# Zeros in 48 small transfers, the last sums inverted as columns, the last group normalised on VectorE

## The chip, the cores and the metric

One core of a Trainium2 chip runs the whole program in one launch. The metric is the device time of one execution in microseconds (us), lower is better. Five engines work side by side: TensorE (PE, with its weight loads as PEld), VectorE (DVE), ScalarE (ACT), GpSimd (POOL) and SyncE (SP, which here issues nearly all transfers). Each runs its own instructions in the order in which they are written, and they wait for one another by semaphores that are placed by hand.

## The reference

x holds 2048 tokens of 128 values. Three residual steps follow one another, each on a layer norm of x:

```python
def ffn(x):                      # hidden 512, gelu exact, 8 experts, top 2, 2 shared experts
    shared = mean over 2 shared experts of (gelu(x @ sW1 + sb1) @ sW2 + sb2)
    vals, idx = top_k(x @ rW + rb, 2)
    w = softmax(vals) placed at idx
    return shared + sum over experts of w * (gelu(x @ W1 + b1) @ W2 + b2)
def attention(x):                # 16 heads of 64, causal
    k, v = halves of (x @ w_kv_down) @ w_kv_up;  q = x @ w_q
    return softmax(q k^T / 8, causal) v @ w_out
x = x + 0.5 * ffn(norm(x));  x = x + attention(norm(x));  x = x + 0.5 * ffn(norm(x))
```

## The kernel before

**Stages.** By the trace the first FFN takes until about 190 us, the projections until about 255, attention until about 1290, the second FFN until the end. Attention runs over 8 pairs of heads (`pair_body(p)`, p = 0 to 7). Each pair has 8 units, four groups of 512 queries for each of its two heads. While TensorE makes the scores and weighs the values of a unit, ScalarE takes exponentials and VectorE splits the probabilities into a high and a low part (`w_hi`, `w_lo`, line 1420), so that products of rounded parts keep full precision; keys and queries are kept as `k_rows`, `q_rows` and their counterparts `k_cross`, `q_cross`, for head A and head B of a pair.

**The inverse of a unit.** The weighing leaves a row of 512 sums in `raw`. `spread_inverse(p, u)` on SyncE waits until that row is copied out, sends it to 64 partitions (`sums`, 2 KB, line 543), waits for VectorE's reciprocal on 64x8 (`invert`, line 1380), sends the inverses to a row in memory (line 545) and from there broadcast to 64 partitions (line 548), where VectorE multiplies (`normalise`). VectorE's instructions around line 1380 belong to the units that follow, so a late sum holds up the splitting of their probabilities, and TensorE after it.

**SyncE in a pair.** In order: clear rows, load the next pair's weights, the inverse of the last unit of the pair before and of unit 0, `wo_pair`, `duplicate("B")` (two transfers of 512 KB, lines 521 and 522), in pairs 1 to 6 `fill_regions(p - 1)`, the inverses of units 1 and 2, a pair of short rows, units 3 and 4, `duplicate("A")`, units 5 and 6, short rows. `fill_regions` writes zeros to `x_regions` in memory, the pages into which the second FFN scatters its tokens by expert; GpSimd's first scatter there (`scatter_group(0)`) waits for all of them.

**The start of the second FFN.** Its shared experts are units u = 0 to 7 of 4 hidden tiles ht each, on TensorE `first_layer(u)` and `second_layer(u)`. `late_groups(u, ht)` on VectorE puts what is left of attention and of the routing between the splits of the hidden tiles: the last attention unit's inverse (`last_inverse`, one row of 512 on one partition), spread by TensorE (`spread_last`) and multiplied (`last_normalise`), the last group of 512 tokens returned to the residual (`return_group(3)`), its layer norm (`stats`, `apply`), the turned rows split (`split_xnT`), its experts chosen (`choose_first`, `choose_second`), its tokens placed (`place_group`), and the list of work units with their pages (`first_units`, `units_places`). GpSimd's `apply_group` normalises rows, `turn_group` on TensorE turns them. Then GpSimd scatters the rows (`scatter_group`), and the routed units i follow, 128x3 rows each: SyncE's `load_units(f)` brings their weights (`load_weights`, 1 MB for a unit, into `w_hi` and `w_lo` in turn) and rows (`load_rows`, into three slots `xs`), TensorE turns the rows (`turn_rows`) and VectorE splits them (line 1141).

Of the kernel before, what the change touches and what calls it, by code (L numbers as in the profile page):

```python
# [48 lines left out]
def macaron_kernel(nc, x, w_kv_down, w_kv_up, w_q, w_out, rW, rb, W1, b1, W2, b2, sW1, sb1, sW2, sb2, out):  # L49
# [90 lines left out]
    with ExitStack() as ctx:  # L140
# [143 lines left out]
        ones_row = qk_stage[DH:DH + 1, 1, BANK:BANK + DH]  # L284
# [50 lines left out]
        ones_ready, last_spread = sem("ones_ready"), sem("last_spread")  # L335
# [60 lines left out]
        def _(sp):  # L396
# [56 lines left out]
            def load_units(f):  # L453
                if f == 0:
                    sp.wait_ge(placed, 3)
                    sp.wait_ge(b_saved, 16)
                else:
                    sp.wait_ge(units_placed, 1)
                for i in range(2):
                    load_weights(f, i)  # L460
                if f == 0:
                    for e in range(S + 4, S + 6):
                        save_split(e)
                sp.wait_ge(x_scattered, 16 * TOP * TILES * (f + 1))
                for i in range(XS):
                    load_rows(f, i)

                for i in range(2, ROUTED):
                    if i > XS and i + 1 < ROUTED:
                        load_rows(f, i + 1)  # L470
                    load_weights(f, i)
                    if i == XS:
                        load_rows(f, i)
                        load_rows(f, i + 1)
                    if f == 0 and 3 <= i < 5:
                        save_split(S + 3 + i)
# [61 lines left out]

            def spread_inverse(p, u):

                unit = UNITS * p + u
                sp.wait_ge(o_copied, unit + 1 + CR_O)
                sp.dma_start(sums[:, u % 2, :], raw[DH:DH + 1, u % 2, :]).then_inc(sums_spread, 16)
                sp.wait_ge(inverted, unit + 1)
                sp.dma_start(inv_row[u % 2].rearrange("(p c) -> p c", p=DH), inv_sums[:, u % 2, :])\
                  .then_inc(inv_gathered, 16)
                sp.wait_ge(inv_gathered, 16 * unit + 16)
                sp.dma_start(inv_place(unit), inv_row[u % 2:u % 2 + 1, :].broadcast_to([DH, BANK]))\
                  .then_inc(inv_spread, 16)

            def fill_regions(part):

                times = FILL_TIMES // (PAIRS - 2)
                if part == 0:
                    sp.wait_ge(constant_parts, 5)
                rows = x_regions.rearrange("r c -> (r c)").rearrange("(p n k) -> p n k", p=FILL_ROWS, k=FILL_COLS)
                sp.dma_start(rows[:, part * times:(part + 1) * times, :],
                             k_rows["B"][2:2 + FILL_ROWS, 0:FILL_COLS].bitcast(F32).rearrange("p (o k) -> p o k", o=1)
                             .broadcast_to([FILL_ROWS, times, FILL_COLS])).then_inc(regions_filled, 16)

            def pair_body(p, first=False, last=False):
# [12 lines left out]
                if isinstance(p, int) and 1 <= p < PAIRS - 1:  # L574
                    fill_regions(p - 1)
# [31 lines left out]
        def _(pool):  # L607
# [107 lines left out]
            def scatter_group(g, k):  # L715
                if g == 0:
                    pool.wait_ge(regions_filled, 16 * (PAIRS - 2))
# [83 lines left out]
            apply_group(3)  # L801
# [170 lines left out]
        def _(dve):  # L972
# [63 lines left out]
            def last_inverse():  # L1036

                dve.wait_ge(o_copied, UNITS * PAIRS + CR_O)
                dve.reciprocal(raw[DH:DH + 1, 1, :], raw[DH:DH + 1, 1, :]).then_inc(inverted, 1)
# [6 lines left out]
            def late_groups(u, ht):  # L1046
# [4 lines left out]
                if (u, ht) == (0, 2):  # L1051
                    last_normalise()
                if (u, ht) == (1, 0):
                    return_group(GROUPS - 1)
                    dve.wait_ge(returned, GROUPS)
                    stats(2, 3)
                if (u, ht) == (1, 3):
                    split_xnT(1, 2)
                if (u, ht) == (2, 2):
                    split_xnT(1, 3)  # L1060
                if (u, ht) == (2, 3):
                    choose_first(LATE)
                if (u, ht) == (3, 1):
                    choose_second(LATE)
                if (u, ht) == (4, 0):
                    place_group(LATE, 0)
                if (u, ht) == (4, 1):
                    place_group(LATE, 1)
                if (u, ht) == (4, 3):
                    first_units(1)  # L1070
                if (u, ht) == (5, 1):
                    units_places(1)
# [398 lines left out]
            def route_group(n):  # L1471

                g = group_behind(n, STATS_LAG)
                if g is not None:
                    dve.wait_ge(returned, g + 1)
                    stats(2, g)
                    if g == 0:
                        dve.memset(ones_row, 1.0).then_inc(ones_ready, 1)
# [33 lines left out]
        def _(pe):  # L1512
# [56 lines left out]
            def spread_last():  # L1569

                pe.wait_ge(inverted, UNITS * PAIRS)
                pe.wait_ge(ones_ready, 1)
                pe.matmul(bank[6][0:DH, :], ones_row, raw[DH:DH + 1, 1, :], start=True, stop=True).then_inc(last_spread, 1)
# [20 lines left out]
            def ffn(f):  # L1594
# [106 lines left out]
                for u in range(SHARED):  # L1701
# [3 lines left out]
                    if f:  # L1705

                        if u == 0:
                            spread_last()
# [3 lines left out]
                        if u == 2:  # L1712
                            gate_group(2)
                            gate_group(3)
                    if u:
# [3 lines left out]
                    if f and u == 3:  # L1719
                        count_group(LATE)  # L1720
# [230 lines left out]
```

## Time and profile before

| what | value |
|---|---|
| time, median of 3 runs | 1470.12 us (1470.0 to 1471.19) |
| the profiled execution, its own time | 1473.32 us |
| its span, first to last instruction | 1471.2 us |
| mean granted TensorE clock, as a share of full speed | 0.944 |
| busy share of the span: PE, PEld, DVE, ACT, POOL | 88%, 63%, 77%, 69%, 29% |

The profiled execution is one run with the profiler on; its time is the span and 2.1 us around it. Busy time is that of instructions in work, so an engine that waits for a semaphore is idle. A row of a timeline gives the start, the duration, the engine (SPq is the queue that SyncE issues), the line of the code, the operation, what is written and read, and in brackets how long the engine was idle just before and what released it.

### The profile page before, as it was taken

How to read it: one execution, taken by the hardware profiler on the slowest of the kernel's cores; microseconds unless marked ns; L12 is line 12 of the kernel's file. 1: busy time of each engine (PE TensorE's matmuls, PEld its weight loads, DVE VectorE, ACT ScalarE, POOL GpSimd, SP SyncE). 2: the span in 40 equal slices, each digit the busy share in tenths (PEclk: the TensorE clock that was granted, in tenths of full speed). 3: DMA queues.
4: the chain of work that ended last, by engine and by line, in shares of the span. 5: the costliest groups of instructions: out<-in, count | busy, mean ns of one | idle time of the engine just before them, and what ended most of it. 6: DMA issues, size and time to landing. Idle time of an engine off the chain costs nothing.

```text
span 1471.2 us, 21258 instructions
## 1 busy us (share of the span) xinstructions
PE 1294.2 (88%) x6286; PEld 933.2 (63%) x6286; DVE 1128.2 (77%) x2530; ACT 1015.4 (69%) x2104; POOL 426.7 (29%) x428
## 2 busy tenths in 40 slices
PE   6979848999889979997997999799979999888993
PEld 5779725666556646655664665466556666566992
DVE  7867666879777867987696788779876897777674
ACT  4868623787758758685866778586857778566881
POOL 5735635220302112030203022020302020555463
PEclk9999966999989989998999999899989999999997
DMA  9888421101211030103103010301121010205783
GB/s 303 288 291 290 145 63 35 39 9 40 63 33 41 11 85 9 37 21 79 38 10 86 9 41 14 82 9 41 44 52 37 9 42 13 78 17 169 240 289 90
DMA packets 80882, 120.93 MB, mean 82 GB/s; under 512 B 24793, under 2 KB 62867, under 8 KB 72562
## 3 DMA queue, kind: packets, MB, share of 16 engines
q1 hardware_dynamic: 75264, 111.13, 26.3%
q0 software_dynamic: 5504, 8.45, 1.7%
q8 instruction: 50, 0.82, 0.2%
q14 instruction: 64, 0.52, 0.1%
HBM read 68.01 MB, written 36.07 MB: 71 GB/s over the span
## 4 chain that ended last, share of the span: by engine, by line
PE 61%; DVE 10%; DMA 8%; ACT 8%; issue 7%; POOL 4%; SPq 3%; POOLq 0%; DVEq 0%; ACTq 0%
PE bank L1855 7%; PE bank L1785 7%; PE bank L1857 7%; PE bank L1856 6%; PE bank L1832 6%; PE bank L1833 6%; DMA sums<-raw 5%; PE bank L1758 4%; PE bank L1763 2%; DVE w_hi L1420 2%; POOL x_sorted L697 2%; ACT w_hi L941 2%; PE bank L1869 2%; PE bank L1647 2%; PE bank L1648 2%
## 5 line engine op out<-in xcount | busy, mean ns | idle before, releaser
L939 ACT ACTIVATE hbuf<-bank 128x512 f32<-128x512 f32 (+3 forms) x640 | 343.0, 536 | 279.8 <-PE bank L1833 106.7
L1420 DVE TENSOR_TENSOR w_hi<-hbuf,w_hi 128x512 fp32r<-128x512 f32 (+3 forms) x640 | 419.2, 656 | 100.9 <-ACT w_hi L941 53.7
L941 ACT ACTIVATE w_hi<-bank 128x512 fp32r<-128x512 f32 (+3 forms) x640 | 340.1, 531 | 0.0
L1357 DVE TENSOR_REDUCE max_part<-bank 128x1 f32<-128x512 f32 x384 | 261.0, 684 | 27.4 <-PE bank L1785 23.5
L1855 PE MATMUL bank<-w_hi,w_lo 128*65 128x512 f32 (+1 forms) x320 | 130.5, 408 | 62.3 <-DVE w_hi L1420 61.2
L1354 DVE CUSTOM_DVE_ANT_0 bank<-bank,mask_qk 128x128 f32<-128x128 f32 (+3 forms) x256 | 125.3, 493 | 34.5 <-PE bank L1785 34.0
L766 POOL TENSOR_TENSOR k_cross_B<-qk_stage,k_rows_B 64x512 fp32r<-64x512 f32 x32 | 42.0, 1313 | 376.6 <-ACT k_rows_B L890 376.5
L766 POOL TENSOR_TENSOR xnT_lo<-qk_stage,w_lo 64x512 fp32r<-64x512 f32 x32 | 40.9, 1279 | 362.4 <-ACT qk_stage L898 362.1
L1785 PE MATMUL bank<-w_lo,w_hi 65*128 65x512 f32 (+2 forms) x320 | 139.3, 450 | 1.5 <-DVE max_part L1357 1.0
L729 POOL DMA_INDIRECT y_parts<-xn,row_u x108 | 107.6, 996 | 102.4 <-DVE xn L1125 77.8
L1832 PE MATMUL bank<-w_hi,w_lo 67*128 67x512 f32 (+1 forms) x320 | 127.7, 399 | 9.8 <-ACT w_hi L941 6.3
L1855 PE MATMUL bank<-w_hi,v_B 128*65 128x512 f32 (+1 forms) x320 | 122.3, 382 | 10.0 <-DVE w_hi L1420 9.8
L1832 PE MATMUL bank<-q_rows_B,k_rows_B 128*128 128x512 f32 (+1 forms) x320 | 127.1, 397 | 2.2 <-ACT w_hi L941 1.8
L1785 PE MATMUL bank<-k_rows_B,q_rows_B 128*128 128x512 f32 (+2 forms) x320 | 125.6, 392 | 1.0
L1833 PE MATMUL bank<-xnT_hi,xnT_lo 128*128 128x512 f32 (+1 forms) x320 | 120.1, 375 | 0.0
L1857 PE MATMUL bank<-w_hi,w_lo 128*65 128x512 f32 (+1 forms) x320 | 118.5, 370 | 0.0
L1856 PE MATMUL bank<-w_hi,w_lo 128*65 128x512 f32 (+1 forms) x320 | 118.4, 370 | 0.0
L1833 PE MATMUL bank<-q_cross_B,k_cross_B 128*128 128x512 f32 (+1 forms) x320 | 117.2, 366 | 0.0
L1857 PE MATMUL bank<-w_hi,v_B 128*65 128x512 f32 (+1 forms) x320 | 115.6, 361 | 0.0
L1856 PE MATMUL bank<-w_hi,v_B 128*65 128x512 f32 (+1 forms) x320 | 115.1, 360 | 0.0
L1855 PEld LDWEIGHTS bank<-w_hi,w_lo 128*65 128x65 f32 x320 | 44.7, 140 | 101.8 <-DVE w_hi L1420 83.0
L870 ACT ACTIVATE hbuf<-bank,bias_cols 128x384 f32<-128x384 f32 x144 | 86.2, 599 | 23.5 <-PE bank L1649 17.6
(256 smaller groups left out, 2830.6 us busy)
## 6 DMA issues: line engine op xcount, KB each, us to landing
w_hi<-w_split SPq DMA_DIRECT2D x19, 1024.0 KB, 4.9
w_lo<-w_split SPq DMA_DIRECT2D x19, 1024.0 KB
x_regions<-k_rows_B SPq DMA_DIRECT2D x6, 1548.0 KB, 13.1
w_split<-split SPq DMA_DIRECT2D x6, 1024.0 KB, 5.1
qk_stage<-in_L_ffn_W SPq DMA_DIRECT2D x16, 256.0 KB, 6.7
qk_stage<-y_parts SPq DMA_DIRECT2D x16, 256.0 KB, 5.0
xnT_lo<-w_lo SPq DMA_DIRECT2D x8, 512.0 KB, 5.0
xnT_hi<-w_hi SPq DMA_DIRECT2D x8, 512.0 KB, 6.6
```

Of the source, the lines that this page charges most:

```text
L729: pool.indirect_dma_start(y_parts, bass.IndirectOffsetOnAxis(row_u[:, i, a:a + 1], 0), y_tok[i % Y_RING][:, a, :], None, bounds_check=TOP ...
L939: act.activation(prob[:, n % 2, 0:width], bank[n % 2][:, 0:width], ACT.Exp, scale=SCALE)
L941: act.activation(prob_hi[:, n % 4, 0:width], bank[n % 2][:, 0:width], ACT.Exp, scale=SCALE)\
L1354: dve.tensor_tensor_reduce(src, src, mask_qk[:, BANK - width:BANK], 1.0, -BIG, ALU.add, ALU.max, max_part[:, i, part:part + 1]).then_inc(m ...
L1357: dve.reduce_max(max_part[:, i, part:part + 1], src, axis=AX.X).then_inc(mx_read, 1)
L1420: dve.tensor_tensor(prob_lo[:, n % 2, 0:width], prob[:, n % 2, 0:width], prob_hi[:, n % 4, 0:width].bitcast(F32), ALU.subtract).then_inc(p ...
L1785: pe.matmul(dst[:, 0:width], q_rows[h][rows, i * P:(i + 1) * P], k_rows[h][rows, part * BANK:part * BANK + width], start=True, stop=True). ...
L1832: pe.matmul(dst[:, 0:width], k_rows[h][rows, keys], q_rows[h][rows, queries], start=True, stop=False)
L1833: ins = pe.matmul(dst[:, 0:width], k_cross[h][:, keys], q_cross[h][:, queries], start=False, stop=not diagonal)
L1855: pe.matmul(dst, hi, prob_hi[:, n % 4, cols], start=j == 0, stop=False)
L1856: pe.matmul(dst, lo, prob_hi[:, n % 4, cols], start=False, stop=False)
L1857: pe.matmul(dst, hi, prob_lo[:, n % 2, cols], start=False, stop=j == GQ * g + GQ - 1).then_inc(pv_mm, 1)
```

## The change

The diff has these parts. `fill_regions` becomes 48 transfers of 32 x 1548 elements (193.5 KB each) in place of six of 1548 KB, one at the head of `spread_inverse` for each of units 8 to 55 of the attention. The last unit's sums are turned into four columns of 128 by TensorE (`gather_last`), inverted there by VectorE, and spread by four matmuls; this and `last_normalise` now stand ahead of the first split, and `return_group(3)` one hidden tile earlier. The last group's layer norm is applied on VectorE (`apply(2, 3)`) and no longer on GpSimd, and the routing behind it moves some hidden tiles earlier. `load_units` issues the rows of routed units ahead of the weights of the unit before, in both FFNs.

```diff
-        ones_row = qk_stage[DH:DH + 1, 1, BANK:BANK + DH]
+        one = qk_stage[DH:DH + 1, 1, BANK:BANK + 1]
+        last_inv = qk_stage[:, 1, BANK + 1:BANK + 1 + GQ]
...
                 for i in range(2, ROUTED):
-                    if i > XS and i + 1 < ROUTED:
+                    if i + 1 < ROUTED:
                         load_rows(f, i + 1)
                     load_weights(f, i)
-                    if i == XS:
-                        load_rows(f, i)
-                        load_rows(f, i + 1)
...
+            def fill_regions(part):
+
+                if part == 0:
+                    sp.wait_ge(constant_parts, 5)
+                rows = x_regions.rearrange("r c -> (r c)").rearrange("(p n k) -> p n k", p=FILL_ROWS, k=FILL_COLS)
+                sp.dma_start(rows[:, part, :], k_rows["B"][2:2 + FILL_ROWS, 0:FILL_COLS].bitcast(F32))\
+                  .then_inc(regions_filled, 16)
+
             def spread_inverse(p, u):
 
                 unit = UNITS * p + u
+                if 0 <= unit - UNITS < FILL_TIMES:
+                    fill_regions(unit - UNITS)
                 sp.wait_ge(o_copied, unit + 1 + CR_O)
...
                 duplicate("B", 2 * p + 1)
-                if isinstance(p, int) and 1 <= p < PAIRS - 1:
-                    fill_regions(p - 1)
                 spread_inverse(p, 1)
...
-                    pool.wait_ge(regions_filled, 16 * (PAIRS - 2))
+                    pool.wait_ge(regions_filled, 16 * FILL_TIMES)
...
             rstd(2, 3)
-            apply_group(3)
...
-                dve.wait_ge(o_copied, UNITS * PAIRS + CR_O)
-                dve.reciprocal(raw[DH:DH + 1, 1, :], raw[DH:DH + 1, 1, :]).then_inc(inverted, 1)
+                dve.wait_ge(last_gathered, 1)
+                dve.reciprocal(last_inv, bank[6][:, 0:GQ]).then_inc(inverted, 1)
...
                 if (u, ht) == (0, 0):
                     last_inverse()
-                if (u, ht) == (0, 2):
                     last_normalise()
-                if (u, ht) == (1, 0):
+                if (u, ht) == (0, 3):
                     return_group(GROUPS - 1)
                     dve.wait_ge(returned, GROUPS)
                     stats(2, 3)
+                if (u, ht) == (1, 1):
+                    apply(2, 3)
                 if (u, ht) == (1, 3):
                     split_xnT(1, 2)
                 if (u, ht) == (2, 2):
                     split_xnT(1, 3)
-                if (u, ht) == (2, 3):
                     choose_first(LATE)
+                    choose_second(LATE)
                 if (u, ht) == (3, 1):
-                    choose_second(LATE)
+                    place_group(LATE, 0)
+                    place_group(LATE, 1)
                 if (u, ht) == (4, 0):
-                    place_group(LATE, 0)
-                if (u, ht) == (4, 1):
-                    place_group(LATE, 1)
-                if (u, ht) == (4, 3):
                     first_units(1)
-                if (u, ht) == (5, 1):
+                if (u, ht) == (4, 2):
                     units_places(1)
...
-                pe.matmul(bank[6][0:DH, :], ones_row, raw[DH:DH + 1, 1, :], start=True, stop=True).then_inc(last_spread, 1)
+                for t in range(GQ):
+                    ins = pe.matmul(bank[6][0:DH, t * P:(t + 1) * P], last_inv[:, t:t + 1].broadcast_to([P, DH]), ident[:],
+                                    start=True, stop=True)
+                ins.then_inc(last_spread, 1)
+
+            def gather_last():
+
+                pe.wait_ge(o_copied, UNITS * PAIRS + CR_O)
+                pe.wait_ge(ones_ready, 1)
+                for t in range(GQ):
+                    ins = pe.matmul(bank[6][:, t:t + 1], raw[DH:DH + 1, 1, t * P:(t + 1) * P], one, start=True, stop=True)
+                ins.then_inc(last_gathered, 1)
...
                         if u == 0:
+                            gather_last()
                             spread_last()
                             last_output()
...
+                        if u == 3:
+                            count_group(LATE)
                     if u:
                         second_layer(u - 1)
...
-                    if f and u == 3:
-                        count_group(LATE)
```

On SyncE in a pair (before, from `wo_pair` on; `gate` and `w_lo` are the places that the inverses are broadcast to):

```order
L572 DMA wo_pair<-in_L_attn_w_out 128x128
L521 DMA k_cross_B<-k_rows_B 64x2048
L522 DMA q_cross_B<-q_rows_B 64x2048
L557 DMA x_regions<-k_rows_B 32x8x1548
L543 DMA sums<-raw 64x1x8
L545 DMA inv_row<-inv_sums 64x8
L548 DMA gate<-inv_row 64x512
L543 DMA sums<-raw 64x1x8
```

and after the change:

```order
L570 DMA wo_pair<-in_L_attn_w_out 128x128
L519 DMA k_cross_B<-k_rows_B 64x2048
L520 DMA q_cross_B<-q_rows_B 64x2048
L542 DMA x_regions<-k_rows_B 32x1548
L551 DMA sums<-raw 64x1x8
L553 DMA inv_row<-inv_sums 64x8
L556 DMA gate<-inv_row 64x512
L542 DMA x_regions<-k_rows_B 32x1548
L551 DMA sums<-raw 64x1x8
```

One large transfer behind the duplicates has become one of an eighth of its size, and another stands ahead of the next unit's sums.

On SyncE in the second FFN, with the first routed units (`xnT` holds the slots of rows; the other rows load registers or bias columns). Before:

```order
L450 DMA xnT<-x_regions 128x3x129
...
L435 ISA
L435 DMA w_hi<-w_split 128x2048
...
L437 DMA bias_cols<-b_cols 128x5
...
L435 ISA
L435 DMA w_lo<-w_split 128x2048
...
L437 DMA bias_cols<-b_cols 128x5
L449 TENSOR_LOAD page_u
...
L450 ISA
L450 DMA xnT<-x_regions 128x3x129
```

and after the change:

```order
L451 DMA xnT<-x_regions 128x3x129
L450 TENSOR_LOAD page_u
...
L451 ISA
L451 DMA xnT<-x_regions 128x3x129
L435 TENSOR_LOAD expert_u
...
L436 ISA
L436 DMA w_hi<-w_split 128x2048
...
L438 DMA bias_cols<-b_cols 128x5
L450 TENSOR_LOAD page_u
...
L451 DMA xnT<-x_regions 128x3x129
```

The rows of a further unit now stand ahead of the weights, where two weight transfers stood ahead of them.

On VectorE at the end of attention and the first unit of the second FFN (`q_rows_B` and `k_rows_B` hold low parts of hidden tiles, `hbuf<-raw,bank` is `last_normalise`). Before:

```order
L993 TENSOR_SCALAR stat<-mean_var 128x4
L1039 RECIPROCAL raw<-raw 1x512
L1096 TENSOR_TENSOR q_rows_B<-hbuf,q_cross_B 128x512 x2
L1044 TENSOR_TENSOR hbuf<-raw,bank 64x512
L1096 TENSOR_TENSOR q_rows_B<-hbuf,q_cross_B 128x512 x2
L1403 TENSOR_TENSOR resid<-bank,resid 128x512
L988 BN_STATS bn<-resid 128x6 x4
...
L1096 TENSOR_TENSOR k_rows_B<-qk_stage,k_cross_B 128x512 x3
```

and after the change:

```order
L988 TENSOR_SCALAR stat<-mean_var 128x4
L1034 RECIPROCAL qk_stage<-bank 128x4
L1039 TENSOR_TENSOR hbuf<-raw,bank 64x512
L1089 TENSOR_TENSOR q_rows_B<-hbuf,q_cross_B 128x512 x3
L1396 TENSOR_TENSOR resid<-bank,resid 128x512
L983 BN_STATS bn<-resid 128x6 x4
...
L1089 TENSOR_TENSOR q_rows_B<-hbuf,q_cross_B 128x512
L1089 TENSOR_TENSOR k_rows_B<-qk_stage,k_cross_B 128x512
L997 TENSOR_SCALAR x_rows<-resid,mean_var,stat 128x128 x4
L1089 TENSOR_TENSOR k_rows_B<-qk_stage,k_cross_B 128x512 x2
```

The reciprocal is 128 wide by 4 and is followed at once by the product, one split moved behind them, and the four normalisations (`x_rows`) stand between two splits of unit 1.

## Rows read from the trace of the kernel before

**Rows 1.** Waits in attention, 250 to 1264 us: total, times, longest.
```profile
DVE inv_sums L1380 <- DMA sums<-raw: 54.2, 9, 8.6
```
**Rows 2.** Timeline of SyncE's queue, pair 1.
```profile
396.69 2.37 SPq L557 DMA_DIRECT2D x_regions<-k_rows_B  x1
399.10 2.20 SPq L543 DMA_DIRECT2D sums<-raw  x1
```
**Rows 3.** Timeline of VectorE, line 1380: pairs 1, 6 and 7.
```profile
389.51 0.18 DVE L1380 RECIPROCAL inv_sums<-sums 64x8 f32<-64x8 f32 x1
410.00 0.20 DVE L1380 RECIPROCAL inv_sums<-sums 64x8 f32<-64x8 f32 x1 [8.49 <-DMA sums<-raw]
427.67 0.18 DVE L1380 RECIPROCAL inv_sums<-sums 64x8 f32<-64x8 f32 x1
...
1054.65 0.18 DVE L1380 RECIPROCAL inv_sums<-sums 64x8 f32<-64x8 f32 x1
...
1092.98 0.19 DVE L1380 RECIPROCAL inv_sums<-sums 64x8 f32<-64x8 f32 x1
...
1187.39 0.18 DVE L1380 RECIPROCAL inv_sums<-sums 64x8 f32<-64x8 f32 x1
1200.65 0.20 DVE L1380 RECIPROCAL inv_sums<-sums 64x8 f32<-64x8 f32 x1 [1.25 <-DMA sums<-raw]
1216.12 0.18 DVE L1380 RECIPROCAL inv_sums<-sums 64x8 f32<-64x8 f32 x1
```
**Rows 4.** Timeline of TensorE, pair 1.
```profile
410.83 0.69 PE L1855 MATMUL bank<-w_hi,w_lo 128*65 128x512 f32 x1 [7.88 <-DVE w_hi L1420]
```
**Rows 5.** Stretches: length, busy time per engine (instructions), granted clock, DMA share, GB/s.
```profile
410.00:413.00 3.00, 2.17 (x5) 1.51 (x6) 2.67 (x7) 1.09 (x2) 0.00 (x0) 0.50 0.02 3
...
1296.20:1299.60 3.40, 3.40 (x16) 3.40 (x17) 1.39 (x2) 0.67 (x2) 2.79 (x3) 0.51 0.12 39
1324.00:1337.00 13.00, 12.94 (x61) 10.23 (x59) 11.49 (x36) 10.47 (x19) 9.95 (x10) 1.00 0.15 47
1361.40:1367.00 5.60, 5.60 (x25) 5.60 (x26) 2.27 (x5) 2.31 (x6) 0.00 (x0) 0.72 0.15 36
```
**Rows 6.** Timeline of SyncE's queue, pair 7.
```profile
1193.95 2.37 SPq L522 DMA_DIRECT2D q_cross_B<-q_rows_B  x1
1196.37 0.60 SPq L543 DMA_DIRECT2D sums<-raw  x1
```
**Rows 7.** Transfers issued from 1193 to 1202 us: KB, us to landing.
```profile
q_cross_B<-q_rows_B SPq DMA_DIRECT2D x1, 512.0 KB, 6.5
...
sums<-raw SPq DMA_DIRECT2D x1, 2.0 KB, 4.3
```
**Rows 8.** Timeline of SyncE's queue, pair 6, unit 0.
```profile
1051.05 0.60 SPq L543 DMA_DIRECT2D sums<-raw  x1
```
**Rows 9.** Transfers of sums, the whole run.
```profile
DMA to landing us min/median/max: 1.7/1.9/11.2
```
**Rows 10.** Timeline of TensorE, both FFNs.
```profile
92.29 0.52 PE L1674 MATMUL bank<-ident,xnT 128*128 128x128 f32 x3 [1.63 <-DVE xnT_lo L1141]
...
1296.20 0.76 PE L1582 MATMUL bank<-ident,yT 128*128 128x128 f32 x2 [0.97 <-DVE hbuf L1044]
...
1308.01 0.66 PE L1543 MATMUL bank<-ident,x_rows 128*128 128x128 f32 x4 [2.11 <-POOL x_rows L705]
...
1361.37 0.90 PE L1674 MATMUL bank<-ident,xnT 128*128 128x128 f32 x3 [2.30 <-DMA xnT<-x_regions]
```
**Rows 11.** Timeline of VectorE, second FFN.
```profile
1290.76 3.35 DVE L1039 RECIPROCAL raw<-raw 1x512 f32<-1x512 f32 x1
...
1358.81 0.55 DVE L1141 TENSOR_TENSOR xnT_lo<-bank,xnT_hi 128x384 fp32r<-128x384 f32 x1
```
**Rows 12.** Line 1002: ns of one (min/median/max), first and last start.
```profile
L1002 DVE TENSOR_SCALAR x_rows<-resid,mean_var,stat x16: 332/338/1422, 7.8 to 18.8; 128x128 f32<-128x128 f32 x16
```

More of the change, by code:

```diff
@@ L334, in macaron_kernel @@
         second_rows, regions_filled = sem("second_rows"), sem("regions_filled")
-        ones_ready, last_spread = sem("ones_ready"), sem("last_spread")
+        ones_ready, last_gathered, last_spread = sem("ones_ready"), sem("last_gathered"), sem("last_spread")
         xs_mm, xs_rounded, xs_split = sem("xs_mm"), sem("xs_rounded"), sem("xs_split")
@@ L549, in spread_inverse @@
                   .then_inc(inv_spread, 16)
[L551 to L559, printed above, removed]
             def pair_body(p, first=False, last=False):
@@ L1477, in route_group @@
                     if g == 0:
-                        dve.memset(ones_row, 1.0).then_inc(ones_ready, 1)
+                        dve.memset(one, 1.0).then_inc(ones_ready, 1)
                 g = group_behind(n, TURN_LAG + 1)
```

## The prediction

> **What bounds the kernel now.** The slices of the page come first: TensorE is the fullest engine, 88% of the span, so idle TensorE time that nothing refills is what can be won. The view of waits for attention comes next, since attention takes most of the span: VectorE waited 54.2 us there for one small transfer, sums<-raw, nine times, 8.6 us at most [rows 1]. The timeline of the queue that SyncE issues then says why. In pair 1 the 2 KB of sums are issued at 399.10, right behind the 1548 KB of zeros issued at 396.69 [rows 2]; VectorE's reciprocal on them starts at 410.00 after 8.49 us of waiting [rows 3], and TensorE stood idle for 7.88 us until 410.83 [rows 4]. TensorE then resumes at a granted clock of 0.50, its lower level of 1.2 GHz [rows 5].
>
> Pair 7 carries no zeros and otherwise does the same, so it is the price list. From unit 0's reciprocal to unit 1's takes 20.49 us in pair 1 (410.00 - 389.51) and 13.26 in pair 7 (1200.65 - 1187.39); from unit 0's to unit 2's it takes 38.16 in pair 1, 38.33 in pair 6, and 28.73 in pair 7 [rows 3]. The excess over pair 7 is thus 9.43 in the first and 9.60 in the last of the six pairs; the six lie between 9.43 and 9.89 and add up to 58.3 us. Of pair 1's 9.43, 7.23 passed before unit 1's reciprocal (the zeros in the queue) and 2.20 after it (the low clock).
>
> **Part 1, the zeros.** Six transfers of 1548 KB become 48 of 193.5 KB, each at the head of one unit's sums. I take a transfer's time in the queue to go with its size: 7.23 / 8 = 0.9 us. Three kinds of units have to be told apart.
> - Unit 1 of six pairs, right behind the two 512 KB duplicates. In pair 7 the second duplicate is issued at 1193.95 and lands 6.5 us later, at 1200.45; the sums, issued at 1196.37, land 4.3 us later, at 1200.67 [rows 6, 7]. They wait for the queue, and 0.9 us more of queue is 0.9 us on the path: 6 x 0.9 = 5.4 us. VectorE would wait 1.25 + 0.9 = 2.15 us instead of 8.49.
> - Unit 0, whose sums go out as soon as the unit before is done. The tightest of the six is pair 6's: issued at 1051.05, its reciprocal runs at 1054.65 without waiting [rows 3, 8]; landing takes 1.9 us in the median [rows 9], so 3.60 - 1.9 = 1.7 us are spare. A fill takes 0.60 us of issue (that of the sums in rows 8) and 0.9 of queue, 1.5: hidden, by little. Where that cover is gone, the 0.9 is paid as at unit 1.
> - The other units, at which SyncE has waited for the sums: the fill is issued in that wait, at nothing.
>
> Small transfers have a floor, though: no sums landed in less than 1.7 us [rows 9]. If that floor stood in the queue for each transfer, a fill would cost 0.9 + 1.7 = 2.6 us. The row against it is pair 7's: sums landed 0.22 us after the duplicate ahead of them [rows 6, 7], so most of the floor ran beside that duplicate. I take 0.9, with 0 and 2.6 as bounds.
> The Trainium skill (DMA: Bandwidth & Descriptors, "Anatomy of one DMA" and "Rules for kernel authors") speaks against this edit: a transfer has a fixed part of about 2.0 us beside its bytes at 436 GB/s, and many small ones should be coalesced. By its figures, as an estimate, 48 x (2.0 + 0.45) = 118 us of transfers replace 6 x (2.0 + 3.6) = 34. If that stood on the path the change would lose; by pair 7's rows the fixed part overlaps.
>
> The clock: with TensorE's gap down to some 1.5 us (7.88 - 7.23 + 0.9), does it still fall? Turning three blocks of rows took 0.52 us after a lone gap of 1.63 us (92.29) and 0.90 after one of 2.30 (1361.37) [rows 10], so a gap of 1.63 left the clock up. I take no fall. Attention gains 58.3 - 5.4 = 52.9 us.
>
> **Parts 2 and 3, the start of the second FFN.** Before, one reciprocal on a single partition takes 3.35 us (1290.76), TensorE's last output starts at 1296.20 after a gap of 0.97, and the stretch that follows runs at a clock of 0.51 for 3.40 us [rows 5, 10, 11]. After, TensorE turns the sums into columns, and a reciprocal 128 wide by 4 stands on VectorE. No row has it; a 64x8 one takes 0.18 [rows 3], and I take 0.2. But it must now wait for TensorE to pass the first layer of unit 0 and the four gathering matmuls, so the chain is TensorE to VectorE to TensorE to VectorE to TensorE, with two gaps near the 0.97 of before. I give it 0.4 us, and up to 1.7 more (half of 3.40) if the clock stays up.
> VectorE then takes the last group's normalisation: four tensor_scalar at 0.338 us, 1.35 us [rows 12], and TensorE's wait of 2.11 us at 1308.01 for GpSimd's version goes away [rows 10]. Against it, VectorE was busy 11.49 of 13.00 us between 1324 and 1337 [rows 5] and gets this and the routing earlier than before; whoever queues behind there (the splits of units 1 to 4) makes the second layers wait on TensorE. I take 2.0 us for all of it, the bounds being -1.4 (nothing comes back and VectorE's 1.35 us stand on the path) and 3.8 (2.11 and the clock).
> The routing ends earlier, so GpSimd's scatters can start earlier; TensorE takes the rows only after its shared experts, so that is hidden work.
>
> **Part 4, the order of loads.** The diff also moves the routed rows ahead of the weights. At 1361.37 TensorE waited 2.30 us for rows 3, and 1361.4 to 1367.0 then ran at 0.72 [rows 5, 10]. With rows 3 ahead of two weight transfers of 1 MB, the next to be late is VectorE's split of the rows before, which ends at 1359.36 (1358.81 + 0.55) [rows 11]; TensorE had been idle since 1359.07, so 2.0 of 2.30 go, less something for the queue: 1.9. The low clock goes with it: 5.6 x (1 - 0.72) = 1.6. Together 3.5, bounds -2.3 (the weights of unit 2, now later, become a second wait as long as this one) and 3.9 (2.30 and 1.6). In the first FFN the lone gap at 92.29 is VectorE's [rows 10], so nothing is due there.
>
> **Sum.** 52.9 + 2.0 + 3.5 = 58.4 us, taken from the profiled execution's own 1473.3 (span 1471.2 and 2.1 around it): 1414.9. The median of the runs is 1470.1, 3.2 below that one, so the forecast is 1470.1 - 58.4 = 1411.7. Its own range: all bounds good, 58.3 + 3.8 + 3.9, gives 1404; a fill of 1.5 us (its issue and its queue) at unit 1 and nothing from the other parts, 58.3 - 9.0, gives 1421.
>
> **Rivals.** (A) The clock still falls after unit 1's shorter wait. For it: after the 2.30 us gap at 1361.37 the clock was 0.72 [rows 5, 10], and unit 1's gap is an estimate that need grow by only 0.8 to reach that; against it, the gap at 92.29 [rows 10]. It gives back pair 1's 2.20 us, some 2.4 in the mean of the six ((58.3 - 6 x 7.23) / 6 = 2.5 at most), 14.4 us: 1426. (B) The floor stands in the queue: 1.7 more at each of six unit 1s, 10.2, and with a gap of over 3 us the clock falls too, 14.4: 1411.7 + 24.6 = 1436. (C) Slower than before: the fills are paid not at 6 units but at all 48, since each stands ahead of its own sums on one queue. This decides once a fill costs (58.3 + 5.5) / 48 = 1.33 us each; at 2.6 it is 1470.1 - 63.8 + 124.8 = 1531. For it: the order puts every fill there; against it: the 1.7 us spare at unit 0, and the waits that SyncE spends ahead of the other sums. (D) The change does not do what it says: the stall at unit 1 is not the zeros' size but something else in that place, and only the 5.5 us of the other parts come: 1464.6. Against it: pair 7, 1.25 instead of 8.49 us.
>
> **Chances.** Forecast 0.62; A 0.13; B 0.12; C 0.03; D 0.04; the rest of 0.06 is mixtures below 1404 or between A and B. The range of 1402 to 1431 holds the forecast's own range, A and the mixtures beside them, and leaves out B, C and D. A measurement of this kernel tells 0.2% (2.9 us) from no change: faster 0.95, same 0.02 (a C near its break-even), slower 0.03.
>
> **What would show it.** In the changed profile, VectorE's wait for the sums should be about 2.1 us in pairs 1 to 6 at unit 1 and nothing at the other units; unit 0's to unit 2's reciprocal 29.6 us; the clock after unit 1 full. At the start of the second FFN TensorE should not wait for GpSimd, its waits there for VectorE should grow instead; turning rows 3 should wait under 0.5 us. The forecast is wrong if waits for sums show up at other units (then the spare time was not there), if the clock after unit 1 reads 0.5 (A), or if the routed rows' weights are waited for.

## The result, and the profile after

The changed kernel took 1416.18 us in the median (1414.13 to 1417.66, 4 runs), the kernel before beside it 1470.65: a ratio of 0.9625, 95% interval 0.9604 to 0.9645. That is 54.5 us less, where 58.4 were forecast; the forecast time of 1411.7 lies 4.5 us below, and the range held the time.

The profiled execution of the changed kernel took 1417.45 us (span 1415.3, 55.9 less than before). First the two issues behind pair 1's duplicates, then VectorE's reciprocals in pairs 1, 3, 5 and 7, which answer to [rows 2, 3]:

```profile
394.68 2.07 SPq L542 DMA_DIRECT2D x_regions<-k_rows_B  x1
396.79 2.32 SPq L551 DMA_DIRECT2D sums<-raw  x1
```

```profile
387.48 0.18 DVE L1373 RECIPROCAL inv_sums<-sums 64x8 f32<-64x8 f32 x1
401.26 0.20 DVE L1373 RECIPROCAL inv_sums<-sums 64x8 f32<-64x8 f32 x1 [1.77 <-DMA sums<-raw]
416.74 0.19 DVE L1373 RECIPROCAL inv_sums<-sums 64x8 f32<-64x8 f32 x1
...
634.87 0.18 DVE L1373 RECIPROCAL inv_sums<-sums 64x8 f32<-64x8 f32 x1
649.49 0.20 DVE L1373 RECIPROCAL inv_sums<-sums 64x8 f32<-64x8 f32 x1 [2.63 <-DMA sums<-raw]
666.54 0.18 DVE L1373 RECIPROCAL inv_sums<-sums 64x8 f32<-64x8 f32 x1
...
885.79 0.18 DVE L1373 RECIPROCAL inv_sums<-sums 64x8 f32<-64x8 f32 x1
901.10 0.20 DVE L1373 RECIPROCAL inv_sums<-sums 64x8 f32<-64x8 f32 x1 [2.84 <-DMA sums<-raw]
916.58 0.18 DVE L1373 RECIPROCAL inv_sums<-sums 64x8 f32<-64x8 f32 x1
...
1134.64 0.18 DVE L1373 RECIPROCAL inv_sums<-sums 64x8 f32<-64x8 f32 x1
...
1163.42 0.18 DVE L1373 RECIPROCAL inv_sums<-sums 64x8 f32<-64x8 f32 x1
...
1221.10 0.18 DVE L1373 RECIPROCAL inv_sums<-sums 64x8 f32<-64x8 f32 x1
```

Unit 1's wait fell from 8.49 us to 1.77 in pair 1 (1.78 to 1.82 in pairs 2, 4 and 6), and to 2.63 and 2.84 in pairs 3 and 5. No unit in pairs 1 to 6 other than unit 1 waits for its sums. From unit 0 to unit 2 pair 1 takes 29.26 us (forecast 29.6), pair 3 31.67, pair 5 30.79. TensorE's gaps there, and the stretches behind them, answer to [rows 4, 5]:

```profile
402.09 0.45 PE L1859 MATMUL bank<-w_hi,w_lo 128*65 128x512 f32 x1 [1.17 <-DVE w_hi L1413]
...
650.32 0.45 PE L1859 MATMUL bank<-w_hi,w_lo 128*65 128x512 f32 x1 [2.02 <-DVE w_hi L1413]
...
901.93 0.45 PE L1859 MATMUL bank<-w_hi,w_lo 128*65 128x512 f32 x1 [2.22 <-DVE w_hi L1413]
```

```profile
401.26:416.74 15.48, 14.65 (x72) 10.37 (x73) 15.42 (x33) 10.90 (x23) 0.00 (x0) 1.00 0.08 23
649.50:666.50 17.00, 16.17 (x72) 11.22 (x73) 15.96 (x33) 10.90 (x23) 0.00 (x0) 0.90 0.07 21
901.10:916.60 15.50, 14.67 (x73) 10.37 (x74) 15.44 (x34) 10.90 (x23) 0.00 (x0) 1.00 0.07 22
```

The clock stayed up behind the gap of 2.22 us and fell behind the one of 2.02; the fall cost 1.6 us (17.05 from unit 1 to unit 2 in pair 3, 15.48 in pairs 1 and 5). In the second FFN, TensorE's last output, the turning of group 3, a second layer's wait and the turning of rows 0, 3 and 4 (against [rows 10]):

```profile
1245.50 0.58 PE L1585 MATMUL bank<-ident,yT 128*128 128x128 f32 x1 [0.77 <-DVE hbuf L1039]
...
1255.02 0.27 PE L1536 MATMUL bank<-ident,x_rows 128*128 128x128 f32 x1
...
1279.07 0.50 PE L1650 MATMUL bank<-q_cross_B,w_hi 128*128 128x512 f32 x1 [1.22 <-DVE q_rows_B L1089]
...
1298.79 0.27 PE L1677 MATMUL bank<-ident,xnT 128*128 128x128 f32 x1
...
1306.90 0.30 PE L1677 MATMUL bank<-ident,xnT 128*128 128x128 f32 x1 [0.43 <-DVE xnT_lo L1134]
...
1311.76 0.27 PE L1677 MATMUL bank<-ident,xnT 128*128 128x128 f32 x1
```

The waits for GpSimd (2.11 us) and for rows 3 (2.30) are gone. Cut at the same instructions in both profiled executions, the 55.9 us come from:

| stretch | before | after | difference | forecast |
|---|---|---|---|---|
| start to pair 1's unit 0 | 389.51 | 387.48 | -2.0 | 0 |
| pair 1's unit 0 to pair 7's unit 2 | 826.61 | 775.94 | -50.7 | -52.9 |
| to the last reciprocal of line 1380 (1271.53, 1221.10) | 55.41 | 57.68 | +2.3 | 0 |
| to turning rows 0 (1351.38, 1298.79) | 79.85 | 77.69 | -2.2 | -2.0 |
| to turning rows 4 (1367.73, 1311.76) | 16.35 | 12.97 | -3.4 | -3.5 |
| to the end | 103.47 | 103.54 | +0.1 | 0 |

The expectations below call the last cut but one "rows 0 to rows 5"; it is the fifth turn, rows 4 when counted from 0.

### The profile page after: what moved, and what is told of

Read it like the earlier page. It is cut to its first block, busy times and chain, and to the rows that moved or that the text cites. A ratio compares the mean times of both kernels' runs of the same rounds, so it can differ in the third digit from the quotient of the medians.

```text
span 1415.3 us, 21326 instructions
## 1 busy us (share of the span) xinstructions
PE 1282.1 (91%) x6300; PEld 926.9 (65%) x6300; DVE 1122.7 (79%) x2534; ACT 1014.6 (72%) x2104; POOL 422.8 (30%) x424
## 4 chain that ended last, share of the span: by engine, by line
PE 64%; DVE 10%; ACT 8%; issue 7%; DMA 5%; POOL 3%; SPq 2%; POOLq 0%; DVEq 0%; ACTq 0%
PE bank L1859 7%; PE bank L1861 7%; PE bank L1789 7%; PE bank L1860 7%; PE bank L1836 6%; PE bank L1837 6%; PE bank L1762 4%; DVE w_hi L1413 3%; POOL x_sorted L693 2%; PE bank L1767 2%; DMA sums<-raw 2%; ACT w_hi L936 2%; PE bank L1650 2%; PE bank L1873 2%; PE bank L1651 2%
## 5 line engine op out<-in xcount | busy, mean ns | idle before, releaser
L1859 PE MATMUL bank<-w_hi,w_lo 128*65 128x512 f32 (+1 forms) x320 | 127.6, 399 | 23.9 <-DVE w_hi L1413 22.7
L1789 PE MATMUL bank<-k_rows_B,q_rows_B 128*128 128x512 f32 (+2 forms) x320 | 122.1, 382 | 1.0
L1861 PE MATMUL bank<-w_hi,w_lo 128*65 128x512 f32 (+1 forms) x320 | 115.8, 362 | 0.0
L1860 PE MATMUL bank<-w_hi,w_lo 128*65 128x512 f32 (+1 forms) x320 | 115.7, 361 | 0.0
L1836 PEld LDWEIGHTS bank<-w_hi,w_lo 67*128 67x128 f32 x320 | 60.7, 190 | 44.5 <-ACT w_hi L936 21.5
## 6 DMA issues: line engine op xcount, KB each, us to landing
x_regions<-k_rows_B SPq DMA_DIRECT2D x48, 193.5 KB, 2.8
```

The lines of the kernel that those rows point to most:

```text
L1789: pe.matmul(dst[:, 0:width], q_rows[h][rows, i * P:(i + 1) * P], k_rows[h][rows, part * BANK:part * BANK + width], start=True, stop=True). ...
L1836: pe.matmul(dst[:, 0:width], k_rows[h][rows, keys], q_rows[h][rows, queries], start=True, stop=False)
L1859: pe.matmul(dst, hi, prob_hi[:, n % 4, cols], start=j == 0, stop=False)
L1860: pe.matmul(dst, lo, prob_hi[:, n % 4, cols], start=False, stop=False)
L1861: pe.matmul(dst, hi, prob_lo[:, n % 2, cols], start=False, stop=j == GQ * g + GQ - 1).then_inc(pv_mm, 1)
```

## The experiments

Each kernel ran beside the kernel before on the same chip. Ratios are to that.

| kernel | median, us | ratio, 95% interval |
|---|---|---|
| fills_only | 1421.4 | 0.9658 (0.9636 to 0.9679) |
| rest_only | 1467.7 | 0.9963 (0.9950 to 0.9977) |
| big_moved | 1415.4 | 0.9614 (0.9592 to 0.9637) |
| small_same_place | 1471.7 | 1.0003 (0.9987 to 1.0018) |
| whole_moved | 1411.1 | 0.9591 (0.9569 to 0.9613) |
| none_at_unit1 | 1410.8 | 0.9599 (0.9574 to 0.9624) |
| two_at_unit1 | 1428.6 | 0.9707 (0.9686 to 0.9728) |
| old_load_order | 1417.1 | 0.9616 (0.9591 to 0.9641) |
| load_order_only | 1468.5 | 0.9982 (0.9969 to 0.9995) |
| boundary_only | 1466.2 | 0.9971 (0.9956 to 0.9986) |
| apply_on_gpsimd | 1419.0 | 0.9647 (0.9632 to 0.9662) |
| wide_memset | 1409.2 | 0.9587 (0.9562 to 0.9611) |

**The zeros alone, and all but the zeros.** fills_only puts the new `fill_regions` and its place into the kernel before; rest_only puts the old ones back into the changed kernel. The place, as fills_only moves it:

```diff
+                if 0 <= unit - UNITS < FILL_TIMES:
+                    fill_regions(unit - UNITS)
...
-                if isinstance(p, int) and 1 <= p < PAIRS - 1:
-                    fill_regions(p - 1)
```

> The kernel before with the 48 small transfers alone. Theory (the stall of unit 1 is the time of the bytes that stand ahead of its sums, and the clock that falls behind it): unit 0's to unit 2's reciprocal falls from 38.2 to about 29.3 us in pairs 1 to 6, as in the changed kernel, and the run gains about 51 us of the change's 54.5: 1419. Rival (the other parts carry more than the 5.5 us that the forecast gave them): under 45 us gained, over 1425.

> The changed kernel with the six large transfers of zeros put back in their place. Theory: only what the second FFN gained stays, 5.5 us by the traces: about 1465, with the waits of 8.5 us at unit 1 back. Rival (the parts need one another): less than 3 us, within 0.2% of before.

By the ratios and 1471 us before, the zeros alone gained 50 us and the rest 5.4; together 56, where the change gained 55. The two add up. No trace of rest_only is read, since its profiled execution took 4269.8 us; that its waits of 8.5 us at unit 1 are back is not shown.

**Size or place.** big_moved leaves the six transfers whole and issues them behind the short rows that follow unit 2; small_same_place issues eight small ones in a row in the old place. First big_moved's edit, then the call in small_same_place, whose `fill_regions` is the one of the change.

```diff
                 duplicate("B", 2 * p + 1)
-                if isinstance(p, int) and 1 <= p < PAIRS - 1:
-                    fill_regions(p - 1)
                 spread_inverse(p, 1)
                 spread_inverse(p, 2)
                 max_rows("B", 2 * p + 1)
+                if isinstance(p, int) and 1 <= p < PAIRS - 1:
+                    fill_regions(p - 1)
                 spread_inverse(p, 3)
```

> The kernel before with the six transfers of 1548 KB left whole, but issued behind the short rows that follow unit 2, ahead of unit 3's sums, where SyncE waits anyway. Theory (only what stands ahead of unit 1's sums counts): the whole stall goes, unit 0's to unit 2's reciprocal as in pair 7, 28.7 us, and 58 us are gained: 1412. Rival (the size itself is at fault, a large transfer delays whatever small ones follow it): the stall moves to unit 3, whose reciprocal then waits several us in each of six pairs, and less than 30 us are gained: over 1440.

```diff
                 if isinstance(p, int) and 1 <= p < PAIRS - 1:
-                    fill_regions(p - 1)
+                    for part in range(8 * p - 8, 8 * p):
+                        fill_regions(part)
```

> The kernel before with each large transfer cut in eight, all eight issued one behind the other in the old place. Theory (bytes count, not the number of transfers): the same stall, 8.5 us within 1, and a time within 0.3% of before, 1466 to 1475. Rival (each transfer has a floor that stands in the queue, 1.7 us by the shortest landing): 8 x 1.7 = 13.6 us more in each of six pairs less the one floor of before, some 71 us slower: 1541.

Pair 1 of big_moved, with its transfers of zeros (KB, us to landing), and pair 1 of small_same_place:

```profile
389.43 0.18 DVE L1380 RECIPROCAL inv_sums<-sums 64x8 f32<-64x8 f32 x1
402.63 0.20 DVE L1380 RECIPROCAL inv_sums<-sums 64x8 f32<-64x8 f32 x1 [1.20 <-DMA sums<-raw]
418.10 0.18 DVE L1380 RECIPROCAL inv_sums<-sums 64x8 f32<-64x8 f32 x1
```

```profile
x_regions<-k_rows_B SPq DMA_DIRECT2D x6, 1548.0 KB, 9.3
```

```profile
390.16 0.18 DVE L1379 RECIPROCAL inv_sums<-sums 64x8 f32<-64x8 f32 x1
410.57 0.20 DVE L1379 RECIPROCAL inv_sums<-sums 64x8 f32<-64x8 f32 x1 [8.41 <-DMA sums<-raw]
428.53 0.18 DVE L1379 RECIPROCAL inv_sums<-sums 64x8 f32<-64x8 f32 x1
```

The place did it. Whole transfers behind unit 2 take the stall away as well (28.67 us from unit 0 to unit 2), land 9.3 us after their issue, and nobody waits for that; unit 3 waits nowhere. Cut in eight in the old place they stall unit 1 as before, 8.41 against 8.49 us, so the number of transfers costs nothing that shows: only bytes ahead of the sums count. The rivals' 1440 and 1541 us are both far off. Taken alone, the move of the whole transfers gives as much as the whole change: a ratio of 0.9614 against 0.9625.

**What a small transfer at unit 1 costs.** none_at_unit1 issues unit 1's fill with unit 2's; two_at_unit1 issues unit 2's with unit 1's; whole_moved is big_moved's edit on the changed kernel.

```diff
-                if 0 <= unit - UNITS < FILL_TIMES:
+                if 0 <= unit - UNITS < FILL_TIMES and unit % UNITS != 1:
                     fill_regions(unit - UNITS)
+                if 0 <= unit - UNITS < FILL_TIMES and unit % UNITS == 2:
+                    fill_regions(unit - UNITS - 1)
```

> The changed kernel, but unit 1's small transfer is issued with unit 2's, so that nothing stands between the duplicates and unit 1's sums. Theory (only unit 1's fill costs anything, the other 42 are hidden): unit 1 waits 1.2 us in pairs 1, 2, 4 and 6 and 1.9 to 2.4 in pairs 3 and 5, as without any fill, and the time is that of the whole transfers moved, 1411. Rival C in part (fills at other units cost too): as the changed kernel, 1416.

```diff
-                if 0 <= unit - UNITS < FILL_TIMES:
+                if 0 <= unit - UNITS < FILL_TIMES and unit % UNITS != 2:
                     fill_regions(unit - UNITS)
+                if 0 <= unit - UNITS < FILL_TIMES and unit % UNITS == 1:
+                    fill_regions(unit - UNITS + 1)
```

> The changed kernel with two small transfers ahead of unit 1's sums and none at unit 2. Theory (bytes in the queue, and a clock that falls behind gaps of about 2 us): unit 1's wait rises from 1.8 to 2.4 to 2.7 us and TensorE's gap from 1.2 to about 2.0; by the bytes alone 6 x 0.9 = 5.4 us more, 1421; if the clock falls in most pairs 2 us each more, up to 1433. Rival (a floor per transfer): 6 x 2.6 = 16 us and the clock, 1446.

> The changed kernel with six whole transfers of 1548 KB in place of the 48, issued behind the short rows that follow unit 2. Theory (a fill at unit 1 costs its 0.4 to 0.8 us and, in one pair, the clock; elsewhere neither size nor number counts): the 5 us that the moved whole transfers had ahead of the fills in pairs 1 to 6 add to the second FFN's 5.5: 1411, a ratio to before of 0.959. Rival (the routing and the loads are what the small transfers made room for): no better than the changed kernel, 1416.

Pair 1 of none_at_unit1, and of two_at_unit1 TensorE's gap in pairs 1 and 2 with the stretches behind them:

```profile
386.69 0.18 DVE L1375 RECIPROCAL inv_sums<-sums 64x8 f32<-64x8 f32 x1
399.89 0.20 DVE L1375 RECIPROCAL inv_sums<-sums 64x8 f32<-64x8 f32 x1 [1.21 <-DMA sums<-raw]
```

```profile
402.47 0.45 PE L1861 MATMUL bank<-w_hi,w_lo 128*65 128x512 f32 x1 [1.99 <-DVE w_hi L1415]
...
526.94 0.45 PE L1861 MATMUL bank<-w_hi,w_lo 128*65 128x512 f32 x1 [1.99 <-DVE w_hi L1415]
```

```profile
401.64:417.12 15.48, 14.65 (x72) 10.35 (x73) 15.43 (x34) 10.91 (x23) 0.00 (x0) 1.00 0.04 10
526.11:543.16 17.05, 16.22 (x72) 11.19 (x73) 16.00 (x33) 10.91 (x23) 0.00 (x0) 0.90 0.03 8
```

From unit 0 to unit 1 pair 1 takes 13.20 us without a fill, 13.78 with one and 14.61 with two: 0.6 us for the first, 0.8 for the second, where 0.9 was forecast. The second also brought TensorE's gap to 1.99 us, behind which the clock fell in four of six pairs (1.6 us in pairs 2 to 4, 2.9 in pair 5) and not in pairs 1 and 6. Behind the same 1.99 us it fell in pair 2 and stayed in pair 1: near 2 us the gap alone does not decide. That is rival A, bought with one more fill; the time of 1428.6 us lies between the two of the theory, 1421 and 1433, and below the 1446 of a floor per transfer. none_at_unit1 and whole_moved stand level, as they should if the fills at other units are free.

**The second FFN's start.** old_load_order undoes the order of the loads in the changed kernel, load_order_only puts it alone into the kernel before, boundary_only puts the last inverse, the last group and the routing there without it; apply_on_gpsimd takes the last group back to GpSimd.

```diff
-                    if i + 1 < ROUTED:
+                    if i > XS and i + 1 < ROUTED:
                         load_rows(f, i + 1)
                     load_weights(f, i)
+                    if i == XS:
+                        load_rows(f, i)
+                        load_rows(f, i + 1)
```

> The changed kernel with the loads of the routed units in their old order. Theory (the wait for rows 3 and the low clock behind it were worth 3.4 us): 3.4 us slower than the changed kernel, 1419.5, with a wait of about 2 us for rows 3 in the second FFN. Rival (the rest of the routing's moves brought the rows early enough anyway): as the changed kernel within 1 us.

> The kernel before with the new order of the routed loads alone. Theory of the prediction (the order removes the wait for rows 3): from turning rows 0 to turning rows 5 TensorE takes about 13.0 us instead of 16.35, and the run is 3.4 us faster, 1467 beside 1470.6. Rival (what removed it is that the routing ends earlier, as the changed kernel with the old order suggests, 13.76 us): the wait for rows 3 stays near 2.3 us and nothing is gained.

> The kernel before with the parts of the second FFN's start alone: the last inverse as columns, the last group on VectorE, the routing earlier; zeros and load order as before. Theory (the earlier routing also brings the rows early enough): from the last output to turning rows 0 about 2 us less than before and from rows 0 to rows 5 about 13.8 us instead of 16.35, 4.7 us faster in all, 1466. Rival (the order of the loads is needed): only the 2 us, 1468.5, with rows 3 waited for about 2.3 us.

```diff
             rstd(2, 3)
+            apply_group(3)
...
-                if (u, ht) == (1, 1):
-                    apply(2, 3)
```

> The changed kernel with the last group's normalisation back on GpSimd. Theory (its wait on TensorE was worth up to 2.1 us): a wait of 1 to 2.5 us of TensorE for GpSimd ahead of turning group 3, and 1 to 2 us more, 1417.5. Rival (the wait was made by the late inverse, not by GpSimd): no such wait, a time within 0.5 us of the changed kernel's.

TensorE's turning of rows 3 in old_load_order, and of rows 0, 3 and 4 in load_order_only and in boundary_only; then the wait that came back in apply_on_gpsimd:

```profile
1307.03 0.30 PE L1680 MATMUL bank<-ident,xnT 128*128 128x128 f32 x1 [0.43 <-DVE xnT_lo L1137]
```

```profile
1353.96 0.27 PE L1671 MATMUL bank<-ident,xnT 128*128 128x128 f32 x1
...
1362.07 0.30 PE L1671 MATMUL bank<-ident,xnT 128*128 128x128 f32 x1 [0.43 <-DVE xnT_lo L1138]
...
1366.93 0.27 PE L1671 MATMUL bank<-ident,xnT 128*128 128x128 f32 x1
```

```profile
1351.73 0.27 PE L1682 MATMUL bank<-ident,xnT 128*128 128x128 f32 x1
...
1359.85 0.30 PE L1682 MATMUL bank<-ident,xnT 128*128 128x128 f32 x1 [0.43 <-DVE xnT_lo L1139]
...
1364.70 0.27 PE L1682 MATMUL bank<-ident,xnT 128*128 128x128 f32 x1
```

```profile
1253.44 0.33 PE L1535 MATMUL bank<-ident,x_rows 128*128 128x128 f32 x1 [2.13 <-POOL x_rows L701]
```

All three show 0.43 us of waiting at rows 3 instead of 2.30, and load_order_only and boundary_only take 12.97 us from rows 0 to rows 4 (1366.93 - 1353.96, 1364.70 - 1351.73). So each edit removes this stall by itself; by their ratios the two whole runs are 2.6 and 4.3 us faster than before. The 13.76 us of old_load_order are no wait for rows: its clock was 0.50 from 1300.1 to 1303.1, behind a wait of 1.34 us for VectorE ahead of rows 1. All 13 traces read here have that wait, and only in this one did the clock fall behind it. So the order is not shown to add anything to the earlier routing. My expectation for old_load_order, 3.4 us slower, missed; that run showed why the next two were needed. GpSimd's wait of 2.13 us came back in apply_on_gpsimd, as its theory said; in the whole time, 1419.0 against 1416.2 us, the loss is not resolved (the intervals of the ratios overlap).

**One short memset.** The +2.3 us of the table lie at the end of pair 7, which no part of the change meant to touch. There TensorE waited 2.21 us for GpSimd's rows instead of 1.30, and its clock fell (0.72 from 1207 to 1213). Before, then after, VectorE and GpSimd ahead of it:

```profile
1254.93 0.11 DVE L1478 MEMSET qk_stage<- 1x64 f32 x1
...
1255.07 0.69 DVE L1420 TENSOR_TENSOR w_hi<-hbuf,w_hi 128x512 fp32r<-128x512 f32 x1
...
1255.00 1.01 POOL L667 TENSOR_TENSOR stat<-stat,minus_half 128x4 f32<-128x4 f32 x1 [64.59 <-DVE stat L993]
```

```profile
1201.97 0.06 DVE L1471 MEMSET qk_stage<- 1x1 f32 x1
...
1202.06 0.69 DVE L1413 TENSOR_TENSOR w_hi<-hbuf,w_hi 128x512 fp32r<-128x512 f32 x1
...
1202.06 1.56 POOL L663 TENSOR_TENSOR stat<-stat,minus_half 128x4 f32<-128x4 f32 x1 [64.40 <-DVE stat L988]
```

The change writes one 1.0 where 64 stood. The memset ends 0.05 us sooner, VectorE's product starts together with GpSimd's power and not 0.07 after it, and the power takes 1.56 us instead of 1.01. All seven traces with the short memset show 1.56 and 2.21, all five with the long one 1.01 and about 1.30. The clock fell behind the longer wait in five of the seven, which take 25.3 to 25.5 us from unit 6 to unit 7. none_at_unit1 and boundary_only, where it stayed up, take 23.8, and the five with the long memset 22.7 to 23.0. So the wait costs 0.9 us, and the clock 1.6 more where it falls. wide_memset turns only this back, in whole_moved:

```diff
-                        dve.memset(one, 1.0).then_inc(ones_ready, 1)
+                        dve.memset(qk_stage[DH:DH + 1, 1, BANK:BANK + DH], 1.0).then_inc(ones_ready, 1)
```

> The kernel with the whole transfers moved, and in it the small memset of VectorE at the end of pair 7 back at 64 values as before (the change made it one value); nothing else. In the traces so far GpSimd's power of 128x4 behind it took 1.01 us where that memset took 0.11, and 1.56 where it took 0.06 and VectorE's next product, with both inputs in on-chip memory, started in the same 10 ns. Theory (who starts first decides, and the shorter memset let VectorE's product in ahead): 1.01 us again, TensorE's wait for GpSimd's rows 1.30 instead of 2.21, from unit 6's to unit 7's reciprocal in pair 7 about 22.9 us instead of 25.4, and 1.5 to 2.5 us less in all: 1409 beside 1411. Rival (the later start is due to something else in the changed start of the second FFN): 1.56 and 2.21 stay, and the time is 1411.

```profile
1198.13 1.01 POOL L665 TENSOR_TENSOR stat<-stat,minus_half 128x4 f32<-128x4 f32 x1 [64.56 <-DVE stat L990]
```

```profile
1202.75 0.33 PE L1538 MATMUL bank<-ident,x_rows 128*128 128x128 f32 x1 [1.32 <-POOL x_rows L703]
```

1.01 and 1.32 are back, and unit 6 to unit 7 takes 22.78 us against 25.45 in whole_moved: the cause is shown. The Trainium skill (SBUF — State Buffer, "Who interferes with whom") has a VectorE instruction with both inputs in SBUF contend with a GpSimd instruction that reads it, and says that the one that issues first wins and the other blocks; these traces agree on GpSimd's side, at 0.55 us a time, while VectorE's product took 0.69 us in both orders. In the whole run the gain is not resolved: 1409.2 and 1411.1 us, with intervals that overlap, and the profiled execution of wide_memset gave it back elsewhere. Its clock fell where whole_moved's did not: once in pair 5 (31.87 us instead of 30.17) and twice between the last reciprocal and rows 0 (77.54 us instead of 75.34). Another 2.6 us behind rows 4 were not followed up. Whether these falls come from the earlier start or by chance is open. wide_memset, whole_moved and none_at_unit1 are the fastest kernels here, 59 to 61 us below before by their ratios.

## Why the prediction held, and where it did not

- **The stall and its price list.** That the bytes of the zeros ahead of unit 1's sums made the stall, and that the low clock came behind it, held: no zeros there, no stall (big_moved), the same bytes in eight pieces, the same stall (small_same_place). Rival D falls.
- **The size of one fill.** 0.9 us was taken. From unit 0 to unit 1, the changed kernel less none_at_unit1 is 0.55 to 0.71 us in the six pairs, 3.6 in all, where the sum had 5.4. Rival B falls: the floor of a landing does not stand in the queue. The Trainium skill (DMA: Bandwidth & Descriptors, "Rules for kernel authors") advises to coalesce; the runs show neither gain nor loss by it here, since whole and small transfers off unit 1 give the same time (1411.1 and 1410.8 us).
- **"I take no fall" of the clock** held in five pairs and failed in pair 3: 1.6 us. In old_load_order and apply_on_gpsimd, whose attention is the same, it stayed up in pair 3 too (15.48 and 15.47 us from unit 1 to unit 2), so this fall comes in some executions only. Rival A was part true, and that 3.6 + 1.6 = 5.2 us came near the 5.4 of the sum is luck.
- **Pair 7 as the price list for all six pairs** failed by 2 us. Pairs 3 and 5 have a surplus of their own without any fill at unit 1 (29.39 and 30.23 us in none_at_unit1, others 28.6 to 28.7). In pair 5 there the duplicates were issued 0.5 us later behind unit 0 than in the others, and the second landed 7.5 us after issue instead of 6.5; in pair 3 it landed after 6.6 us, but the sums 0.7 us behind it instead of 0.2. The only other traffic that sets these two pairs apart in the trace is a few instruction transfers. That these delay anything was not tried, and the kernel before has them in pair 3 too, where unit 0 to unit 1 takes 20.47 us, no more than in pair 1. So the cause stays open.
- **Units 0 and 2 to 7 hide their fills.** Held: no wait for sums at any of them. Rival C falls.
- **Parts 2 and 3.** 2.0 forecast, 2.2 found between these two traces, with the waits as said: none for GpSimd, one of 1.22 us for VectorE instead of 0.74. The columns' reciprocal took 0.18 us. The rise of the clock at the last output did not come in the changed kernel (0.51 from 1245.5 to 1249.0). It did come in two_at_unit1, whose second FFN is the same: 76.08 us from the last reciprocal to rows 0 instead of 77.69. apply_on_gpsimd, at the same full clock, takes 78.33, so GpSimd's version costs 2.2 us. On the other side, fills_only and big_moved, with the start as before, take 78.51 where the kernel before takes 79.85: no wait of 2.11 us there, and a clock that stayed low about twice as long. Set against them the gain is 0.8 us; the 2.2 is that of one pair of traces, and part of its agreement with 2.0 is luck.
- **Part 4** gave 3.4 of the 3.5, but the step that gave it all to the order of the loads failed, and with it "so that is hidden work" of the earlier scatters: the earlier routing alone brings the rows early enough. The two edits are two ways to one gain, which the sum by luck counted once.
- **What the sum did not have** is the 2.3 us behind the short memset, a loss, and 2.0 us ahead of pair 1, a gain. The second is not shown to be the change's: the first reciprocal of line 1380 stands anywhere from 264.2 to 269.2 us in kernels that leave the first FFN alone (fills_only, small_same_place), and in pair 0, unit 0 to unit 2 takes 27.65 us in the kernel before and in big_moved but 26.6 in small_same_place and fills_only, with pair 0 the same in all.

So of the 58.4 us, 1.8 more than reckoned were lost in the six pairs (3.6 + 1.6 + 2.0 against 5.4), 2.3 by the memset; the rest of the gap between 58.4 and 54.5 is within what two medians of this kernel tell apart.

## What to carry to other kernels

When a small, urgent transfer shares a queue with a large one that nobody waits for, move the large one to a place where the issuing engine waits anyway; cutting it up helps only as far as its pieces leave the urgent place, and the piece that stays there is paid. Price an edit by the stretch that already lacks it, but check that the stretches are alike before multiplying. When two edits each make the same data arrive earlier, test each alone before giving either the gain.

## What the runs showed that was not expected

A memset shortened by 0.05 us cost 0.9 us in its stretch, and some 2.5 where the clock fell behind it, since VectorE's product no longer started after GpSimd's instruction (1.01 or 1.56 us for the same one). And TensorE's clock does not follow the length of the last gap alone: behind 1.99 us it fell in one pair and not in another of the same execution, and behind 2.22 us it stayed where it fell behind 2.02. Behind the 1.34 us ahead of rows 1 it fell in one trace of 13. Falls of 0.8 to 1.6 us came in one trace and not in another of kernels that are the same in that stretch, so a difference of that size between two single traces is not yet the edit's.
